# Shared weight chunks in the gate/up stage of an attention and FFN kernel: blocks of one to four row groups instead of single groups, and a fourth x buffer

**Trace summary.** One profiled execution on the slowest core, in us unless ns is written; L12 is line 12 of the kernel. 1 busy time (PEld: TensorE's weight loads), 2 busy tenths in 40 slices (PEclk: granted clock), 3 DMA queues, 4 the chain that ended last, 5 costly groups with the idle time before them and its releaser, 6 DMA issues.

```text
span 2842.3 us, 32726 instructions; the slowest of 8 cores (2824.7 to 2842.3 us)
## 1 busy us (share of the span) xinstructions
PE 2684.5 (94%) x13199; PEld 1278.3 (45%) x13440; DVE 944.1 (33%) x1058; ACT 596.2 (21%) x832; POOL 189.0 (7%) x362
## 2 busy tenths in 40 slices
PE   2499799989999999999999999999999999999997
PEld 2484344434444444444444444444444444444443
DVE  6478778833233232323323232331002001001002
ACT  4577677720000000000000000000002001001002
POOL 1101001101100120110100101000000000000000
PEclk9699999999999999999999999999999999999999
DMA  9999969977967995846737638546667567657642
GB/s 180 192 251 205 215 229 197 199 206 158 173 183 159 174 154 96 116 73 108 96 78 119 87 72 134 76 139 220 239 221 267 192 213 267 230 201 248 232 148 89
DMA packets 89205, 486.11 MB, mean 171 GB/s; under 512 B 9696, under 2 KB 9696, under 8 KB 66656
## 3 DMA queue, kind: packets, MB, share of 16 engines
q0 software_dynamic: 51552, 210.26, 44.4%
q1 hardware_dynamic: 37504, 273.73, 27.6%
HBM read 569.41 MB, written 113.25 MB: 240 GB/s over the span
## 4 chain that ended last, share of the span: by engine, by line
PE 88%; DMA 7%; ACT 2%; issue 2%; DVE 1%; POOL 0%; another core or an unknown queue 0%; ACTq 0%; SPq 0%; DVEq 0%; POOLq 0%
PE ps L600 30%; PE ps L579 30%; PE ps L575 28%; DMA wpk<-gu 6%; DMA xt<-x 1%; DMA wdb<-wdc 1%; ACT junk L768 0%; PE ps L554 0%; DVE S L656 0%; ACT vst L827 0%; ACT junk L766 0%; DVE S L667 0%; DVE S L663 0%; DVE S L650 0%; ACT zb L874 0%
## 5 line engine op out<-in xcount | busy, mean ns | idle before, releaser
L579 PE MATMUL ps<-vT,wpk 128*128 128x512 bf16 (+2 forms) x4544 | 1584.5, 362 | 10.9 <-DMA wpk<-gu 2.4
L575 PE MATMUL ps<-vT,wpk 128*128 128x512 bf16 (+2 forms) x4385 | 1524.3, 361 | 60.5 <-DMA wpk<-gu 47.3
L600 PE MATMUL ps<-wdb,hsb 128*128 128x512 bf16 x4014 | 880.1, 379 | 5.2 <-DMA wdb<-wdc 0.8
L575 PEld LDWEIGHTS ps<-vT,wpk 128*128 128x128 bf16 x4544 | 452.2, 100 | 532.3 <-issue 74.9
L579 PEld LDWEIGHTS ps<-vT,wpk 128*128 128x128 bf16 x4544 | 452.1, 100 | 462.8 <-issue 5.2
L600 PEld LDWEIGHTS ps<-wdb,hsb 128*128 128x128 bf16 x4096 | 400.7, 98 | 484.3 <-issue 1.3
L693 DVE TENSOR_TENSOR h<-sg,ps 128x512 bf16<-128x512 f32 x256 | 175.8, 687 | 1010.2 <-ACT sg L856 1008.0
L856 ACT ACTIVATE sg<-ps 128x512 f32<-128x512 f32 x256 | 152.9, 597 | 1306.5 <-PE ps L579 1302.1
L902 DVE BATCH_NORM_STATS2 st6z<-zb 128x6 f32<-128x512 f32 x64 | 43.2, 690 | 697.9 <-ACT zb L884 697.8
L491 POOL DMA_DIRECT2D wpk<-gu x248 | 131.2, 535 | 1632.2 <-PE ps L579 1533.6
L884 ACT COPY zb<-ps 128x512 f32<-128x512 f32 x64 | 37.0, 583 | 721.3 <-PE ps L600 721.3
(11 more groups left out here) (57 smaller groups left out, 755.4 us busy)
## 6 DMA issues: line engine op xcount, KB each, us to landing
wdb<-wdc SPq DMA_DIRECT2D x64, 2048.0 KB, 8.8
wpk<-gu POOLq DMA_DIRECT2D x248, 512.0 KB, 13.5
wpk<-guc SPq DMA_DIRECT2D x36, 1024.0 KB, 5.9
hsd<-h SPq DMA_DIRECT2D x64, 512.0 KB, 8.8
wdc<-wd POOLq DMA_DIRECT2D x64, 512.0 KB, 33.4
hsb<-hsd SPq DMA_DIRECT2D x32, 1024.0 KB, 11.1
xt<-x SPq DMA_DIRECT2D x16, 1024.0 KB, 12.7
yd<-xt SPq DMA_DIRECT2D x16, 1024.0 KB, 11.5
```

The source lines that it names most:

```text
L575: t.matmul(gp[q % 3][:, w * j:w * j + w], wp[:, 256 * k:256 * k + 128], mv, start=(k == 0), stop=(k == KT - 1), skip_group_check=True)
L579: mm = t.matmul(pp[q % 3][:, w * j:w * j + w], wp[:, 256 * k + 128:256 * k + 256], mv, start=(k == 0), stop=(k == KT - 1), skip_group_chec ...
L600: mm = t.matmul(z, hsb[sc][:, c * G + rt * 128:c * G + rt * 128 + 128], wdb[n % NWB][:, c * HD + q * 512:c * HD + q * 512 + 512], start=(s ...
```

**Starting point.**

| | us |
|---|---|
| median of 3 runs | 2902.39 |
| lowest, highest | 2843.83, 3206.09 |
| profiled execution, its own time | 2843.87 |
| its span on the slowest core (core 2) | 2842.3 |
| PE busy | 2684.5 (94%) |
| DVE busy | 944.1 (33%) |
| ACT busy | 596.2 (21%) |
| GpSimd's DMA queue q0 | 210.26 MB, 44.4% of the 16 DMA engines' span |
| the other large queue q1 | 273.73 MB, 27.6% |
| spans of the eight cores | 2824.7 to 2842.3 |

**Task.**

```python
def _L0_attn_ref(x, weight, bias, decay_value):      # S = 2048, dv0 and dv1 clipped to 0.9..1
    Wr = where(j >= i, w0[i] * dv0 ** (j - i), 0)
    Wc = where(j >= i, w1[j] * dv1 ** (j - i), 0)
    return einsum('bes,st->bet', x, Wr + Wc) + bias

def _L0_ffn_ref(x, w_gate, w_up, w_down):            # H = 2048, I = 8192
    h = silu(x @ w_gate) * (x @ w_up)
    h_sparse = _sparsify_2to4(h)                     # of each 4 neighbours the 2 largest by |h| stay
    return h_sparse @ w_down

x = L0_attn_x                                        # (4, 4096, 2048) float32
x = x + _layernorm(_L0_attn_ref(_layernorm(x), weight, bias, decay_value))
x = x + _layernorm(_L0_ffn_ref(_layernorm(x), w_gate, w_up, w_down))
```

**Modification.**

- The 64 units stand in another order. Group 0 does superchunks 0 to 6; groups 0 and 1 together do 7 to 11; groups 1, 2 and 3 together do 0 to 6; groups 2 and 3 together do 7 to 11; all four do 12 to 15. A chunk is loaded once for each block, 112 loads in all instead of 160, and each load casts from float32; `guc`, its 12 stores and its 36 loads are gone.
- Group 1 is first needed at slot 32 (before: 32), group 2 at slot 72 (before: 64), group 3 at slot 76 (before: 96).
- At the start the first 6 loads wait for nothing on VectorE, and the next 6 for the 3rd, 6th, ... 18th step of the attention. Before, load 2 waited for the 2nd step, load 3 for the 4th, and so on to load 11 for the 20th.
- The x of tile 3 has a buffer of its own, in the place of `habs` and of what follows it, so it is loaded at the start. Later tiles go round in three buffers as before. GpSimd's queue waits for x of tiles 1 to 3 ahead of its first load, before of tiles 1 and 2. The first mask waits for the store of tile 3.
- The casts of w_down go 4 after every superchunk from the third block on (16 times), before 8 after every superchunk of the last 8.

```diff
@@ -24,18 +24,17 @@
...
-K0 = 8
-UNITS = [(g, sp) for g in range(NG) for sp in range(K0)] + \
-        [(g, sp) for sp in range(K0, NSP) for g in range(NG)]
+BLOCKS = [((0,), range(0, 7)), ((0, 1), range(7, 12)), ((1, 2, 3), range(0, 7)),
+          ((2, 3), range(7, 12)), ((0, 1, 2, 3), range(12, NSP))]
+UNITS = [(g, sp) for gs, sps in BLOCKS for sp in sps for g in gs]
 NU = len(UNITS)
...
-LOADS = [4 * sp + r for g in range(NG) for sp in range(K0) for r in range(4)] + \
-        [4 * sp + r for sp in range(K0, NSP) for r in range(4)]
+LOADS = [4 * sp + r for _, sps in BLOCKS for sp in sps for r in range(4)]
 NL = len(LOADS)
-NL0 = 4 * K0
-NKEEP = 12
-NLW = 4 * K0 * NG
+NL0 = 4 * len(BLOCKS[0][1])
+UNIT_LOAD = [i for i, gs in enumerate(gs for gs, sps in BLOCKS for _ in sps) for _ in gs]
 NWP = 6
@@ -57,9 +56,7 @@
...
-    if u < NG * K0:
-        return 4 * u + r
-    return NLW + 4 * ((u - NG * K0) // NG) + r
+    return 4 * UNIT_LOAD[u] + r
@@ -70,14 +67,9 @@
...
-def cast_on_way(n):
-    return n < NL0 or n >= NLW or LOADS[n] >= NKEEP
...
-    return (32 if cast_on_way(n) else 16) * sum(
-        BUF[m] == BUF[n] and cast_on_way(m) == cast_on_way(n) for m in range(n + 1))
+    return 32 * sum(BUF[m] == BUF[n] for m in range(n + 1))
@@ -102,7 +94,7 @@
     vec, sca, ten = ([[] for _ in range(NSLOT)] for _ in range(3))
-    end, x_in, chunk, silu, hmul = {}, {i: 10.0 + 4.0 * i for i in range(3)}, {}, {}, {}
+    end, x_in, chunk, silu, hmul = {}, {i: 10.0 + 4.0 * i for i in range(4)}, {}, {}, {}
     nxt = [0] * 15
@@ -173,10 +165,11 @@
...
-    return i % 3
-X_NEXT = {i: i + 3 for i in range(NT - 3)}
+    return i if i < 4 else (i - 4) % 3
+X_PREV = {i: (i - 4 if i < 7 else i - 3) for i in range(4, NT)}
+X_NEXT = {X_PREV[i]: i for i in X_PREV}
 VEC, SCA, TEN = plan()
@@ -208,7 +201,6 @@
...
     out_d = nc.dram_tensor("out", [R, D], F32, kind="ExternalOutput").ap()
-    guc_d = nc.dram_tensor("guc", [NKEEP, 128, KT * 256], BF16, kind="Internal").ap()
     wdc_d = nc.dram_tensor("wdc", [2, NSC, 128, 8 * HD], BF16, kind="Internal").ap()
@@ -255,7 +247,8 @@
...
         S1 = AA("S1", D, F32, R1 + 24576)
-        xt += [AA("xt2", D, F32, R1 + 32768)]
+        xt += [AA("xt2", D, F32, R1 + 32768), AA("xt3", D, F32, R4 + 12288)]
         w0b = AA("w0b_s", D, BF16, R1 + 40960)
@@ -299,10 +292,8 @@
...
         d_cg = sem("d_cg")
-        d_x = [sem(f"d_x{i}") for i in range(3)]
-        d_y = [sem(f"d_y{i}") for i in range(3)]
-        d_gc = [sem(f"d_gc{i}") for i in range(NKEEP)]
-        d_w = [sem(f"d_w{i}") for i in range(NWP)]
+        d_x = [sem(f"d_x{i}") for i in range(4)]
+        d_y = [sem(f"d_y{i}") for i in range(4)]
         d_wg = [sem(f"d_wg{i}") for i in range(NWP + NE)]
@@ -350,8 +341,8 @@
...
             def load_x(i):
-                if i >= 3:
-                    y.wait_ge(s_vst, i - 2)
+                if i >= 4:
+                    y.wait_ge(s_vst, X_PREV[i] + 1)
                     b = x_buf(i)
@@ -366,14 +357,8 @@
...
             load_x(2)
+            load_x(3)
             y.dma_start(out=eye[:, :], in_=eye_d[:, :]).then_inc(d_eye, 16)
-            def load_w(n):
-                y.wait_ge(d_gc[LOADS[n]], 16)
-                y.wait_ge(s_gu, LAST[PREV[n]] + 1)
-                y.dma_start(out=wpk[BUF[n]][:, :],
-                            in_=guc_d[LOADS[n], :, :]).then_inc(d_w[BUF[n]], 16)
@@ -416,15 +401,12 @@
...
                 u = q // 4
-                n = q + NWP - 1
-                if NL0 <= n < NLW and not cast_on_way(n):
-                    load_w(n)
                 for i in range(NT):
...
                         store_y(i)
-                for i in range(NT - 3):
+                for i in X_NEXT:
                     if V_AT[i] == q:
-                        load_x(i + 3)
+                        load_x(X_NEXT[i])
                 for v in range(3):
@@ -469,7 +451,7 @@
...
             p.dma_start(out=bb[:, :], in_=bb_d[:, :]).then_inc(d_cg, 16)
-            for i in range(1, 3):
+            for i in range(1, 4):
                 p.wait_ge(d_x[i], 16)
@@ -485,29 +467,19 @@
...
                     p.wait_ge(s_gu, LAST[PREV[n]] + 1)
-                    if PREV[n] < NKEEP:
-                        p.wait_ge(d_gc[PREV[n]], 16)
                 for q in range(2):
...
-            for m in range(NLW):
-                if 2 <= m < NKEEP:
-                    p.wait_ge(s_att, 2 * (m - 1))
-                if cast_on_way(m):
-                    load_w(m)
-                if m == NKEEP - 1:
-                    for c in range(NKEEP):
-                        p.wait_ge(d_wg[BUF[c]], landed(c))
-                        p.dma_start(out=guc_d[c, :, :],
-                                    in_=wpk[BUF[c]][:, :]).then_inc(d_gc[c], 16)
             n = 0
-            for m in range(NLW, NL):
+            for m in range(NL):
+                if NWP <= m < NWP + NE:
+                    p.wait_ge(s_att, 3 * (m - NWP + 1))
                 load_w(m)
-                if m % 4 == 3:
-                    for _ in range(8):
+                if m % 4 == 3 and m >= NL0 + 4 * len(BLOCKS[1][1]):
+                    for _ in range(4):
                         if n < 8 * NSC:
@@ -560,7 +532,7 @@
...
                 g = UNITS[u][0]
-                if q < NEA or q % (4 * K0) == 0:
+                if q < NEA or q % 4 == 0:
                     t.wait_ge(s_vcp, 2 * (last_tile(q) + 1))
@@ -568,7 +540,7 @@
...
                     wp = wpk[BUF[n]]
-                    t.wait_ge((d_wg if cast_on_way(n) else d_w)[BUF[n]], landed(n))
+                    t.wait_ge(d_wg[BUF[n]], landed(n))
                     for k in range(KT):
@@ -700,6 +672,9 @@
...
                 v.wait_ge(s_h, q + 1)
+                if u == 0:
+                    v.wait_ge(d_y[3], 16)
                 v.tensor_scalar(habs.bitcast(U16)[:, :], hb.bitcast(U16)[:, :], 0x7FFF,
@@ -835,7 +810,6 @@
...
                         s.wait_ge(s_gu, LAST[c] + 1)
-                        s.wait_ge(d_gc[c], 16)
                 for b in range(2):
...
                     dst = vT.rearrange("p (g k r) -> p g k r", g=NG, k=KT)[
```

**Forecast.** PE was taken to bound the kernel, with gains ahead of about 360 us, where DMA engines are full: 2843 - 40 (chunk waits) - 12 (vector waits) - 8 (clock) + 10 (new waits) = 2793 us, between 2765 and 2834.

**Outcome.** Run time stayed within half a per cent, down by 0.45%.

The kernel with the change takes 2827.6 us (median of 7 runs, six of them 2825.3 to 2828.5) against 2843.8 us for the kernel before (2834.7 to 2843.8). The ratio is 0.9955, with a 95% interval of 0.9939 to 0.9970. It is faster, but by 13 us (by the ratio) to 16 us (by the profiled spans), and not by the 50 us that were forecast.

The account below looks back on a forecast made before the run.

Parts of the forecast that it names:

- Take 40 us off the waits for chunks: PE's idle time put down to chunk loads, near 50 us with 20.0 up to 180 us, would shrink by 40 us.
- A block of one group starves PE, and with the stores gone and 28 loads instead of 32 it hardly should: Single-group block: chunk traffic with x, y and h exceeds a 6.9 us slot; after the change PE should hardly starve.
- 24 of 124 casting loads go: In PE's feed of chunks, the change was said to remove 24 of 124 casting loads.
- The prediction's estimate of 6.3 us of all engines for a chunk: On the casting queue, at 6 us a MB, a chunk of 1.05 MB costs about 6.3 us of all DMA engines.
- The stores of chunks: Ahead of about 360 us, with DMA engines full: removing 12 chunk stores relieves PE's feed, reckoned at 6 us a MB.
- The fourth x buffer and the six ungated loads save 12 us: At the start: tile 3's early x and six ungated loads save about 12 of 31 us of waits for first tiles' vectors.
- A fuller PE spends 8 us less at a low clock: Ahead of about 360 us: a fuller PE spends less time at clocks of 0.72 and 0.83, saving 8 us.
- New waits, 10 us: First load behind a fourth x tile, fixed order at another pace, w_down casts while two groups share: about 10 us back.
- The way to a slower kernel: Group 3 needed at slot 76, 140 us earlier; attention ending 100 us late gives about 2870 us; slower by over 2%: 0.03.

**Why the gain was about a third of what was predicted.**

The change gained 13 to 16 us of 50 forecast. **The main cause:** the gain came only where chunks are shared, from slot 28 on, where PE's waits for chunks fell from 22.6 to 5.3 us. The kernel's start, up to 180 us, where the forecast had saved 12 us of waits for vectors, 8 us of low clock and a part of the 40 us of waits for chunks, gave nothing: PE waited 102.7 us there instead of 97.8. (The 12 stores that went were worth 7 us when put back alone, and the new start cost 8 to 12 us when taken back alone.) Two things held the start, and the change eased neither. The first eight chunks land one after the other, some 6.8 us apart, while the DMA engines are full (share 1.03 from 60 to 120 us). And the steps of the attention stand in an order fixed at build time, which reckons with neither this landing nor the time of an x load. That order was worth more than the whole change: with the same bytes and buffers, and only the order made with 20 us for the first stores of y and loads of x and with the true landing of the first 12 chunks, the kernel took 2799.6 us instead of 2827.6. The waits for chunks at the start stayed even so (23.5 us); what fell were the waits for vectors. The kernel before has the same fault (ScalarE waits 22.1 us for x at the same step); what it would gain from a better order was not run.

Either correction alone gave 5 us or less (2822.9 us with the x times, some 2825 us with the chunk times), since ScalarE, VectorE and TensorE stand behind an x tile and behind slot 1 at about the same time, and each wait covers for the other. The Trainium skill's page "Perfetto Trace Analysis", section "Tensor Engine Instruction (MATMUL, LD_WEIGHTS)", says that VectorE and ScalarE take their instructions in strict order. The traces agree: with the x times alone corrected, the vector of tile 1 was done at 74 us and ScalarE's next instruction, the SiLU of slot 1, ran 30.2 us later, when the chunks of that slot had landed; the sum over x of tile 4, which stood behind it, then ran without a wait at 109.6 us, for an x that had landed at 82 us.

Point by point, as the prediction had it:

- **Take 40 us off the waits for chunks: the step that failed by size.** The waits for chunks were 49.7 us, but 20.0 of them lie ahead of 180 us, where each of the first 12 chunks is needed for the first time and none is shared. Those stayed (23.7 us). Another 7.1 us lay in the rest of the single-group block, and stayed too (7.7 us). Only the 22.6 us behind it were within reach, and 17.3 of them went. Term: 40 predicted, 13 measured over all stretches (16.7 after 180 us, less the 3.7 lost at the start). The waits in reach lay partly later than the prediction looked: it saw PE work nearly without a gap from about 360 us on, but 10.4 us of the waits for chunks came after that, 8.9 of them between 560 and 630 us.
- **A block of one group starves PE, and with the stores gone and 28 loads instead of 32 it hardly should.** The first half was right, the second was not: the waits in slots 12 to 27 were 7.1 us and became 7.7. From 190 to 330 us of the kernel after, the casting queue moved 17.22 MB in 140 us, with 80.3% of the DMA engines; that is 8.5 us for a chunk of 1.05 MB, and a slot takes 6.9. The prediction's estimate of 6.3 us of all engines for a chunk came out at 6.8 us.
- **24 of 124 casting loads go.** It is 12: the kernel loads 124 chunks before and 112 after, and 24 is the number of halves. The 25 MB less on the casting queue are these 12 loads and the 12 stores.
- **The stores of chunks were reckoned by their bytes and cost a tenth of that.** In the kernel before they ran from 118 us on, when the first 12 loads had been issued and GpSimd's queue had nothing more to load until 185 us. Put back alone into the kernel after, they raised the DMA share from 120 to 180 us from 0.20 to 0.82 and cost 7 us, where 12.6 MB at 6 us a MB are 76 us of the DMA engines. Nearly 6 of the 7 are waits for vectors, mostly by one x tile that lands later among the stores.
- **The fourth x buffer and the six ungated loads save 12 us: the sign was wrong.** With the old start (three x buffers, the old gates) and the new units the kernel took about 2815 us, 8 to 12 us less than with the new start, and PE waited 91.3 to 95.4 us up to 180 us instead of 102.7. The buffer gave tile 3 its x early, but the order had a sum over the next x tile at that place: ScalarE waited 21.5 us for tile 4 where it had waited 22.1 us for tile 3. And GpSimd's queue now waited for a fourth x tile, so that the first chunk load was issued at 28.5 instead of 23.0 us.
- **A fuller PE spends 8 us less at a low clock: this did not come, since PE got no fuller.** The granted clock was 0.66 and 0.84 in the two stretches from 60 to 180 us, after 0.72 and 0.83. With the order corrected PE was busy 37.3 and 54.6 of 60 us there instead of 30.2 and 39.5, and the clock was 0.74 and 0.97. An estimate from these rows, PE's busy time there times the missing share of the clock, is 16.3 us for the kernel before, 16.6 for the kernel after and 11.3 with the order corrected. So the step's mechanism is seen where its condition is met.
- **New waits, 10 us.** Of the three named, the later start of the first chunk load was real (5.5 us). What the plan's order lost at the new pace was not told apart. The casts of w_down cost nothing: the first was issued at 615 us, and PE's last wait for a chunk ended at 363 us.
- **The way to a slower kernel, an attention that ends 100 us late for a group 3 needed sooner, did not open.** Group 3 was needed 20 slots earlier, and its last vector came at 580 us (before: 592); no slot waited for it.

The range, 2765 to 2834 us, held 2827.6 only near its upper end.

**What to carry to other kernels.**

A wait shown for DMA does not mean that fewer bytes will shorten it: look at which instruction waits, what stands behind it in its engine's order, and whether the DMA engines are still busy once the bytes are gone. Where a plan made at build time sets the order, give it the landing times that the trace shows, all of them; correcting one of two waits that overlap looks like no gain. And divide a wait total by stretch before taking a share of it off: only waits in the stretch where the change acts can go.

**What the runs showed of the hardware.**

- The load of x of tile 4 (1 MB) was issued at 63.4 us and landed after 18.4 us, while some eight chunk loads were under way on the casting queue; the median of all x loads of that kernel is 12.3 us. The Trainium skill's page "DMA: Bandwidth & Descriptors", section "Queues, rings and completion order", says that each DMA engine goes round the queues that have work, a packet at a time. A full casting queue alone does not explain the longer landing: from 190 to 330 us, with 80.3% of the engines in its hands, four x loads landed in 11.8 to 12.8 us. The load at 63.4 us also had a store of 1 MB issued 0.5 us ahead of it; no run here took these apart.
- With 12 stores more, a DMA share of 0.82 instead of 0.20 over 60 us changed PE's busy time in them by 1.8 us (37.7 and 39.5 us): a full DMA line and a waiting PE can stand beside each other on a page without one being the cause of the other.
- One more buffer and earlier loads made the start slower, by some 7 us at tile 3's vector (158.6 against 166.1 us) and 8 to 12 us in the whole.
